# Second graph convolution: which chunks are gathered while the feature table is still being written

**Profile.** One profiled execution on the slowest core, in us unless ns is written; L12 is line 12 of the kernel. 1 busy time (PEld: TensorE's weight loads), 2 busy tenths in 40 slices (PEclk: granted clock), 3 DMA queues, 4 the chain that ended last, 5 costly groups with the idle time before them and its releaser, 6 DMA issues. The chain is left out here.

```text
span 2742.4 us, 37671 instructions
## 1 busy us (share of the span) xinstructions
PE 2158.2 (79%) x8811; PEld 1397.4 (51%) x8811; DVE 1917.5 (70%) x6111; ACT 1038.9 (38%) x2316; POOL 1784.7 (65%) x1866
## 2 busy tenths in 40 slices
PE   6999766677666998777977588888887688888886
PEld 3555344444334455333333466666665566666664
DVE  8999678867766437655575567776778577777777
ACT  2777530000002330000000555656662655666653
POOL 1777477777773256777776277777771577777770
PEclk7999868787887999766576777887888778788888
DMA  2323233333333564433333344444441444444441
GB/s 86 93 84 95 92 97 105 106 106 105 105 105 99 172 223 146 124 117 114 105 96 95 119 131 132 139 132 136 134 125 38 147 133 130 139 133 139 133 113 48
DMA packets 161909, 320.25 MB, mean 117 GB/s; under 512 B 35670, under 2 KB 101125, under 8 KB 161740
## 3 DMA queue, kind: packets, MB, share of 16 engines
q0 software_dynamic: 86112, 222.25, 28.8%
q1 hardware_dynamic: 73874, 94.14, 10.3%
q10 hardware_dynamic: 1754, 1.83, 0.2%
HBM read 261.64 MB, written 56.45 MB: 116 GB/s over the span
## 5 line engine op out<-in xcount | busy, mean ns | idle before, releaser
L2040 POOL DMA_INDIRECT p_rows<-node_table,by_dst_take x832 | 790.8, 950 | 379.3 <-issue 246.7
L2255 PE MATMUL p_bank<-p_rows,p_hots 128*128 128x272 f32 x1664 | 602.1, 505 | 71.9 <-DVE p_rows L2080 71.4
L2071 DVE TENSOR_TENSOR acc<-acc,p_bank 128x272 f32 x832 | 358.4, 431 | 254.1 <-issue 123.2
L1877 POOL DMA_INDIRECT a_rows<-feature_table,by_src_take x416 | 402.6, 968 | 158.3 <-issue 125.7
L872 POOL DMA_INDIRECT a_rows<-feature_table,by_src_take x416 | 399.6, 961 | 152.8 <-issue 119.4
L642 DVE TENSOR_TENSOR acc<-acc,a_bank 128x256 f32 x832 | 348.8, 419 | 184.3 <-PE a_bank L1978 124.3
L2255 PEld LDWEIGHTS p_bank<-p_rows,p_hots 128*128 128x128 f32 x1664 | 370.6, 243 | 187.9 <-issue 79.6
L1978 PE MATMUL a_bank<-a_rows,a_hots 128*128 128x256 f32 x832 | 359.1, 551 | 85.9 <-DMA a_rows<-feature_table,by_src_take 36.6
L618 DVE TENSOR_SCALAR a_hots<-col,by_src_local,weight 128x128 f32<-128x128 f32 x848 | 297.4, 352 | 107.3 <-issue 63.1
L904 PE MATMUL a_bank<-a_rows,a_hots 128*128 128x256 f32 x832 | 296.1, 483 | 81.0 <-DMA a_rows<-feature_table,by_src_take 47.6
L1978 PEld LDWEIGHTS a_bank<-a_rows,a_hots 128*128 128x128 f32 x832 | 175.7, 252 | 269.5 <-DVE a_hots L618 177.0
(11 more groups left out here) (456 smaller groups left out, 2944.4 us busy)
## 6 DMA issues: line engine op xcount, KB each, us to landing
p_lists<-local_rows SPq DMA_DIRECT2D x52, 512.0 KB, 4.0
feature_table<-f_y SPq DMA_DIRECT2D x25, 896.0 KB, 4.2
feature_table<-a_y SPq DMA_DIRECT2D x25, 896.0 KB, 4.2
a_rows<-feature_table,by_src_take POOLq DMA_INDIRECT x832, 2.7
p_rows<-node_table,by_dst_take POOLq DMA_INDIRECT x832, 2.8
node_table<-h SPq DMA_DIRECT2D x10, 660.0 KB
x_sb<-in_x SPq DMA_DIRECT2D x12, 256.0 KB
sorted_codes<-code_i,dest POOLq DMA_INDIRECT x187
```

The source lines that it names most:

```text
L1877: pool.indirect_dma_start(rows[:, c % DEEP, :], None, table, bass.IndirectOffsetOnAxis(ap=E.take[:, c:c + 1], axis=0)).then_inc(landed[c % ...
L2040: pool.indirect_dma_start(rows[:, c % SLOTS, 0:HROW], None, node_table, bass.IndirectOffsetOnAxis(ap=E.take[:, c:c + 1], axis=0)).then_inc ...
L2071: v.tensor_tensor(part, part, banks[c % BANKS][:, 0:ACCW], ALU.add).then_inc(added, 1)
L2255: pe.matmul(banks[c % BANKS][:, 0:ACCW], hot[:, c % SLOTS, :], rows[:, c % SLOTS, :], start=True, stop=True).then_inc(summed, 1)
```

**Starting point.**

- time, median of 3 runs: 2742.8 us (2738.77 to 2753.8)
- profiled execution: 2744.15 us, span 2742.4 us
- mean granted TensorE clock: 0.805 of full speed
- busy: PE, DVE, POOL, ACT: 79%, 70%, 65%, 38%
- gathers of the second convolution (POOL, L1877): 416, busy 402.6 us, mean 968 ns
- its matmuls (PE, L1978): 832, busy 359.1 us, mean 551 ns
- its additions (DVE, L642, both convolutions): 832, busy 348.8 us, mean 419 ns

**Task.**

```python
def graph_conv(x, row, col, etype, W):          # row = src, col = dst; edges come sorted by dst
    N, C = x.shape
    idx = row * N_EDGE_TYPE + etype
    gathered = x[col]
    s = jax.ops.segment_sum(gathered, idx, num_segments=N * N_EDGE_TYPE)
    cnt = jax.ops.segment_sum(jnp.ones((col.shape[0],), x.dtype), idx, num_segments=N * N_EDGE_TYPE)
    col_data = s / jnp.maximum(cnt, 1.0)[:, None]
    return col_data.reshape(N, N_EDGE_TYPE * C) @ W
...
    h = dual_gn(h, batch_id, gn2_w, gn2_b)
    h = silu(h)
    h = graph_conv(h, row, col, edge_type, conv2_w)
    return h + x
```

**Change tried.** 85 chunks instead of 64 are taken in rows while features are made: 17 rows of five, row j with chunks j, 17+j, 34+j, 51+j and 68+j, and none left for later. There are still 64 places for gathered chunks; 21 chunks (68 to 84, then 64 to 67) go into the place of the turned x instead, each once the two blocks of x that lie there have been multiplied. The eight gathers of `bring` come between rows 4 and 5. The needs are computed at the stage's start, between the statistics, no longer beside the first two feature blocks. The turning of the lists on TensorE moves from behind block 20 to behind block 24, and the reload of x starts 48 chunks later.

```diff
--- before.py
+++ after.py
@@ -41,6 +41,8 @@
 EXTRA = 48
 DEEP = 64
 AHEAD = 48
+BESIDE = 17
+SOONER = 5 * BESIDE
 SPANS_C = -(-CHUNKS // P)
 TROWS = BLOCKS * P
 TCODE = 4096
@@ -1760,39 +1762,36 @@
             return ctx.enter_context(nc.sbuf_tensor(name + n, shape, dt))
         self.own, self.spread, self.turned, self.topped, self.turned_back, self.known = (
             sem(name + n) for n in ("own", "spread", "turned", "topped", "turned_back", "known"))
-        self.block_i, self.block = sb("block_i", [P, DEEP], INT32), sb("block", [P, DEEP])
-        self.per_lane, self.top, self.top_i = sb("per_lane", [P, G16]), sb("top", [G16, 1]), sb("top_i", [1, G16], INT32)
+        self.block_i, self.block = sb("block_i", [P, SOONER], INT32), sb("block", [P, SOONER])
+        self.per_lane, self.top, self.top_i = sb("per_lane", [P, BESIDE]), sb("top", [BESIDE, 1]), sb("top_i", [1, BESIDE], INT32)
 
     def per_lanes(self, v, S, E):
 
         step = Chain(v, self.own)
-        step(v.tensor_scalar(self.block_i[:, :], E.take[:, 0:DEEP], 7, None, ALU.logical_shift_right))
+        step(v.tensor_scalar(self.block_i[:, :], E.take[:, 0:SOONER], 7, None, ALU.logical_shift_right))
         step(v.tensor_copy(self.block[:, :], self.block_i[:, :]))
-        step(v.scalar_tensor_tensor(self.block[:, :], S.etype[:, 0:DEEP], -float(BLOCKS), self.block[:, :], ALU.mult, ALU.add))
-        for b in range(1, DEEP // G16):
-            ins = v.memset(self.block[:, b * G16:b * G16 + b], 0.0)
-        step(ins)
-        v.tensor_reduce(self.per_lane[:, :], self.block[:, :].rearrange("p (b j) -> p j b", j=G16), AX.X, ALU.max).then_inc(self.spread, 1)
+        step(v.scalar_tensor_tensor(self.block[:, :], S.etype[:, 0:SOONER], -float(BLOCKS), self.block[:, :], ALU.mult, ALU.add))
+        v.tensor_reduce(self.per_lane[:, :], self.block[:, :].rearrange("p (b j) -> p j b", j=BESIDE), AX.X, ALU.max).then_inc(self.spread, 1)
 
...
     def keep(self, v, p):
 
         v.wait_ge(self.turned_back, 1)
-        v.tensor_scalar(self.top_i[:, :], p[0:1, P:P + G16], 1.0, None, ALU.add).then_inc(self.known, 1)
+        v.tensor_scalar(self.top_i[:, :], p[0:1, P:P + BESIDE], 1.0, None, ALU.add).then_inc(self.known, 1)
 
 
 def second_convolution(nc, S, E, D, M, layers, sem, name, gn_w, gn_b, conv_w, table, edge_codes, local_rows, acc, x, x_sb, src, dst):
@@ -1812,12 +1811,23 @@
     U, PAUSE = 3, 20
     QUARTS = [(0, 512), (512, 512), (1024, 512), (1536, 256)]
     NQ = len(QUARTS)
-    ROUND = [[b * G16 + j for b in range(DEEP // G16) if j >= b] for j in range(G16)]
-    BETWEEN = [b * G16 + j for b in range(DEEP // G16) for j in range(b)]
+    LATER = SOONER - DEEP
+    LENT = [c for c in range(SOONER - BESIDE, SOONER)] + [c for c in range(DEEP, SOONER - BESIDE)]
+    BRING = 5
+
+    def slot_of(c):
+        return c if c < DEEP else (c - LATER) % DEEP
+
+    def turn_of(c):
+        return 1 if c < DEEP else (c - LATER) // DEEP + 1
+
+    def freed_by(c):
+        return c - SOONER if c < SOONER + DEEP else c - DEEP
     acted, made, out, ready, passed = (sem(name + n) for n in ("acted", "made", "out", "ready", "passed"))
     hot_ready, added, done, cleared, w_loaded = (sem(name + n) for n in ("hot", "added", "done", "cleared", "w_loaded"))
     stored = [sem(f"{name}stored{n}") for n in range(U)]
     landed = [sem(f"{name}landed{n}") for n in range(DEEP)]
+    landed_lent = [sem(f"{name}landed_lent{n}") for n in range(LATER)]
     blanked, x_in = sem(name + "blanked"), sem(name + "x_in")
     sums = blocks_of(acc)[:, :, 0:CH]
     xt = x_sb[:, :, :].rearrange("p b c -> p (b c)").rearrange("p (k n) -> p k n", k=KC)
@@ -1828,6 +1838,12 @@
         banks = [ctx.enter_context(nc.psum_tensor(f"{name}bank{u}", [P, 512], FP32)) for u in range(GRP // 2)]
         hot, rows = sb("hots", [P, PAIR, P]), sb("rows", [P, DEEP, CH])
         H = Needs(nc, ctx, sem, name + "need_")
+
+        def rows_of(c):
+            if DEEP <= c < SOONER:
+                n = LENT.index(c)
+                return xt[:, n % KC, n // KC * CH:(n // KC + 1) * CH], landed_lent[n]
+            return rows[:, slot_of(c), :], landed[slot_of(c)]
         ints = M.reset_flat[:, 0:2 * (LINE + SPANS_C * 2 * P)].bitcast(INT32)
         D.scratch(nc, ctx, sem, name + "win_", acc, ints, hot[:, :, :].rearrange("p a b -> p (a b)"))
         with ExitStack() as first:
@@ -1860,7 +1876,7 @@
                     layer.load(sp)
                 sp.wait_ge(blanked, KC)
                 for b in range(0, BLOCKS - 1, 2):
-                    sp.wait_ge(done, RING + PAIR * (b // 2 + 3))
+                    sp.wait_ge(done, RING + PAIR * (b // 2 + 6))
                     sp.dma_start(x_sb[:, b:b + 2, :], x[b * P:(b + 2) * P, :].rearrange("(b p) c -> p b c", p=P)).then_inc(x_in, 16)
                 sp.dma_start(x_sb[0:LAST, BLOCKS - 1, :], x[(BLOCKS - 1) * P:, :]).then_inc(x_in, 16)
                 sp.wait_ge(x_in, 16 * ((BLOCKS - 1) // 2 + 1))
@@ -1874,41 +1890,45 @@
             @block.gpsimd
             def _(pool):
                 def gather(c):
-                    pool.indirect_dma_start(rows[:, c % DEEP, :], None, table,
-                                            bass.IndirectOffsetOnAxis(ap=E.take[:, c:c + 1], axis=0)).then_inc(landed[c % DEEP], 16)
-                D.bring(pool, edge_codes)
+                    place, signal = rows_of(c)
+                    pool.indirect_dma_start(place, None, table,
+                                            bass.IndirectOffsetOnAxis(ap=E.take[:, c:c + 1], axis=0)).then_inc(signal, 16)
                 pool.wait_ge(H.known, 1)
-                need = [pool.value_load(H.top_i[0:1, j:j + 1], min_val=1, max_val=BLOCKS) for j in range(G16)]
-                for j, row in enumerate(ROUND):
+                need = [pool.value_load(H.top_i[0:1, j:j + 1], min_val=1, max_val=BLOCKS) for j in range(BESIDE)]
+                for j in range(BESIDE):
+                    if j == BRING:
+                        D.bring(pool, edge_codes)
                     pool.wait_ge(ready, need[j])
                     pool.sem_inc(passed, 1)
-                    for c in row:
+                    for c in range(j, SOONER, BESIDE):
+                        if c in LENT:
+                            pool.wait_ge(made, (LENT.index(c) // 2 * 2 + 2) * NQ)
                         gather(c)
                 pool.wait_ge(ready, BLOCKS)
-                for c in BETWEEN:
-                    gather(c)
-                for c in range(DEEP, CHUNKS):
-                    if c % GRP == 0:
-                        pool.wait_ge(done, c + GRP + RING - DEEP)
+                for c in range(SOONER, CHUNKS):
+                    if (c - SOONER) % GRP == 0:
+                        pool.wait_ge(done, freed_by(min(c + GRP, CHUNKS) - 1) + 1 + RING)
                     gather(c)
 
             @block.vector
             def _(v):
                 step = Chain(v, N.own)
+                H.per_lanes(v, S, E)
                 for unit in range(len(UNITS)):
                     N.take_stats(v, unit)
+                    if unit == 3:
+                        H.over_lanes(v, banks[0])
+                    if unit == 9:
+                        H.keep(v, banks[0])
                 N.join(v)
                 N.center(v, step)
                 N.scale_and_bias(v, step)
                 N.steps = step.n
                 v.wait_ge(N.turned, len(UNITS))
                 D.pad(v)
-                H.per_lanes(v, S, E)
                 step = Chain(v, D.own)
                 D.code(v, S, step)
-                H.over_lanes(v, banks[0])
                 D.count(v)
-                H.keep(v, banks[0])
                 D.lay_out(v, S, step, banks[1])
                 D.spread_firsts(v, S, step, banks[1])
                 D.keep_blocks(v, step, banks[2])
@@ -1949,12 +1969,14 @@
 
             @block.tensor
             def _(pe):
+                H.turn(pe, S, banks[0])
                 for unit in range(len(UNITS)):
                     N.turn(pe, S, unit)
+                    if unit == 7:
+                        H.turn_back(pe, S, banks[0])
                 N.over_groups(pe, S)
-                between = {0: [lambda: H.turn(pe, S, banks[0])], 1: [lambda: H.turn_back(pe, S, banks[0])],
-                           6: [lambda: D.sum_counts(pe, S, banks[1])], 8: [lambda: D.turn_firsts(pe, S, banks[1])],
-                           10: [lambda: D.sum_starts(pe, S, banks[2])], 20: [lambda: D.turn(pe, S, banks[3], banks[0])]}
+                between = {6: [lambda: D.sum_counts(pe, S, banks[1])], 8: [lambda: D.turn_firsts(pe, S, banks[1])],
+                           10: [lambda: D.sum_starts(pe, S, banks[2])], BLOCKS - 1: [lambda: D.turn(pe, S, banks[3], banks[0])]}
                 pe.wait_ge(w_loaded, 16 * KC)
                 for b in range(BLOCKS):
                     pe.wait_ge(acted, KC * (b // 5 + 1))
@@ -1974,8 +1996,9 @@
                         M.tensor(pe, S, D)
```

(15 more changed lines are left out.)

**Estimate beforehand.** GpSimd's gathers were taken to bound the stage after the last store: 21 gathers fewer there gain 26 us, less about 1.5 at the start and part of one short block's 6, giving 2720 us, from 2711 to 2734.

**After the run.** About level: a run takes 0.49% less time than it did.

| | before | changed | ratio (95% interval) |
|---|---|---|---|
| time, median of 12 runs | 2744.71 us (2738.77 to 2755.85) | 2733.72 us (2726.45 to 2740.94) | 0.9951 (0.9938 to 0.9963) |
| profiled execution, span | 2742.4 us | 2730.5 us | |
| first feature matmul, after the stage's first instruction | 16.96 us | 17.52 us | |
| last wait of the gathers for a store, after the same | 174.9 us | 167.0 us | |
| gathers from that wait on | 366 | 361 | |

The account below looks back on a forecast made before the run.

Parts of the forecast that it names:

- What bounds the stage: After the last store of features, GpSimd's gathers set the stage's pace, at 1.235 us a gather.
- How many gathers move: Gathers issued before the last store: 54 before, 75 after, so 21 leave the bounded part: 26 us.
- The room on GpSimd: While features are made, GpSimd has room: 83 gathers at 1.235 are 102 us; first row may start near 906.
- The costs that were called free: Turning the lists behind the last block starts TensorE's adding some 9 us later, which costs nothing.
- The cost at the start: At the stage's start TensorE waits about 1.5 us for the needs' first steps.
- The other side: All four first source blocks short, only 55 gathers early, late segments and start leave 2748 us; slower was given 0.05.

**Why the prediction was right in its direction and twice too large.**

**What bounds the stage: right.** The prediction said that GpSimd's gathers set the pace once the features are stored, so that a gather is worth its time only if it moves ahead of the last store. The kernel before, the changed one and four variants of it, with 340 to 366 gathers left from their last wait for a store on, all took 1.263 to 1.266 us a gather from there to the last. The prediction's 1.235 was low, also by its own rows: 32 gathers in 40 us are 1.25. Of two kernels that differ in when each of the 85 chunks is gathered, the one that brings 15 gathers more ahead of the last store has a stage 18.6 us shorter (606.2 against 624.8, counted from the stage's first instruction to the last gather).

The Trainium skill, "DMA: Bandwidth & Descriptors", section "SWDGE vs HWDGE vs iDMA", says that descriptors of DMAs issued from GpSimd are computed in software on that engine. Such work would show as time on GpSimd, and the trace agrees: one gather holds GpSimd 0.946 us, the next follows 0.30 us later, and the DMA engines of the changed kernel were busy 0.40 of the time from 1160 to 1240 us.

**How many gathers move: wrong, and this is the step that failed.** The gathers go in rows that wait together: row j of the changed kernel has chunks j, 17+j, 34+j, 51+j and 68+j. The prediction counted 54 gathers ahead of the last store before and 75 after, "if a row of 17 needs no later block than the row of 16 did", and allowed for part of one short block among the first four. Three of these four blocks are short, with 16 chunks, and they cost 10 gathers; the prediction's price of five for each would have been 15. Chunk 17b+j is then not the j-th chunk of block b but up to the (j+3)-th, which reads later columns. The rows' needs, worked out from the edges, rose from 2, 4, 5, 7 ... to 6, 7, 9, 10 ...; rows 13 to 15 need all 25 blocks, and the last row, which needs only five, is gathered behind them. So 65 gathers and not 75 are free of the last store. In the trace the first row, which needs six blocks and not three, starts at 923.8 us, not at the 906 that was forecast, with 71.5 us of waiting before it.

**The measured outcome comes from this:** the gathers' last wait is for the 23rd block instead of the 24th, and 361 gathers instead of 366 are left behind it. The wait ended 174.9 us after the stage's first instruction before, and at 168.9 in the two variants that keep the turning of the lists behind the last block: 6.0 us. The five gathers are 6.3. That is about 12 us, against 11 us in the medians and 0.5% (13 us) in the ratio. The changed kernel's one profile has 14.2; 2 us of it are an earlier start and faster first feature blocks, at a granted clock of 0.82 over their first 10 us against 0.71 in those two. Counted as the forecast did, 11 gathers in place of 21 come early: 11 x 1.264 = 13.9 us, less 1.5 for the start. That this too gives 12 is partly chance, since the start's cost was made good elsewhere, as told below. With each chunk gathered as soon as its own blocks are stored, 80 of the 85 are free of the last store, and the kernel took 2716.06 us: what the prediction forecast, 2720, was to be had with these 85 chunks, but not in rows of 17.

**The room on GpSimd: right.** The prediction held that 83 gathers, the segments' eight among them, fit beside the features. The changed kernel does not test this, as only 63 lie before its last wait; it spent 24.6 us waiting for stores after the first row. With each chunk gathered as soon as its own blocks are stored, 84 lie before the last wait, and GpSimd still waited 26.1 us for stores after the first. With the last row (chunks 16, 33, 50, 67 and 84, which need five blocks) put first, five more gathers went out early and the wait of row 11 stayed; the kernel took 2726.15 us, 7.6 us less than the changed kernel.

**The costs that were called free: right.** The turning of the lists behind the last block lets TensorE wait 8.9 us before it adds, as forecast (9). With the turning put back behind block 20, TensorE adds at once and the kernel took 2734.18 us against 2733.72. The segments' eight gathers, put back ahead of the rows, left it at 2734.73 us: neither part shows in the program's time. In the traces the turning's place does: between feature blocks it makes the later stores 1.35 us later (19.39 us instead of 18.04 between the same two waits), so moving it out gained that much, which the forecast did not count.

**The cost at the start: right in size.** 1.5 us were forecast for the needs' first steps. The first feature matmul came 0.6 to 1.5 us later after the stage's first instruction than before (16.96 before, 17.5 to 18.5 in the five other kernels). The 1.35 us of the turning make this good. The kernel with each chunk gathered by its own need has the late start and the turning between feature blocks, and its 24th block was counted at 176.4 us, 1.5 later than before. The two variants with the same late start and the turning behind the last block had their 23rd at 168.9, a whole block (6.0 us) ahead of the 174.9 for the 24th before.

**The other side** was put at all four blocks short, with 55 gathers early and no gain. Three are short, and the gain is half of the forecast; the time, 2733.72 us, lies 0.3 us inside the range's slow end (2734). That the range held it is luck: it allowed for part of one short block, and there were three, at less than the price put on each.

What stays open: from the first transpose of the next stage to the end of the span the profiled executions of the six kernels took 1228 to 1241 us, in no order that follows from the change. Why this part varies was not looked into; differences of a few us between the spans of single profiles say nothing on the change.

**What to carry to other kernels.**

Where one engine issues at a fixed pace to the end, count only what is left behind its last wait, and multiply by the pace: here 1.264 us a gather gives the stage of six kernels to within 1 us. When work is grouped by a fixed stride over pieces of varying length (16 or 17 chunks), the worst member sets the group's wait; work out the lengths from the data before counting, and look whether the group issued last is one that could go first. The late start of the faster consumer was free here because the producer hardly waited for it; find that in the producer's waits, not in the consumer's.

**What the runs showed of the hardware.**

Over the whole stretch a gather costs 1.264 us, though start to start it is 1.25 (0.946 and 0.30). The rest, some 5 us in the whole stretch, falls into VectorE's long operations on the segments in the middle of the adding. VectorE and GpSimd in the changed kernel there (timeline):

```profile
1376.11 3.59 DVE L1497 SCALAR_TENSOR_TENSOR a_seg_wide<-a_seg_node 128x3302 f32<-128x3302 f32 x1
1379.74 1.89 DVE L1498 TENSOR_SCALAR seg_reset<-a_seg_wide 128x3302 bf16<-128x3302 f32 x1
```

```profile
1377.07 4.68 POOL L1894 DMA_INDIRECT a_rows<-feature_table,by_src_take  x1 [0.30 <-issue]
1382.05 0.95 POOL L1894 DMA_INDIRECT a_rows<-feature_table,by_src_take  x1 [0.30 <-issue]
```

The gather that begins inside the first operation ends at 1381.75, 0.12 us after the second one ends at 1381.63. The Trainium skill, "SBUF — State Buffer", section "SBUF: two separate sides", under "A bandwidth-pool intuition that's wrong", says that a DMA issued from GpSimd waits for its descriptors while VectorE holds the memory ports that they share, until about 115 ns after VectorE's end; the trace agrees with 0.12 us. This stretch is in all six kernels and is no part of their difference; no run here took it away.
